# An fp16-split tanh product in a recurrent kernel: the first part from a forecast, one stage early

## The edit

Matmul `s` now takes as its 16 stationary columns the rest of tanh of stage `s` and the first fp16 part of tanh of stage `s + 1`. The first part is a rounding of tanh of a forecast: for stages 0 and 2 simply tanh of the stage before (`first_part_as_now`), for stages 1 and 3 tanh of an extrapolated `q` (`first_part_from_forecast`, with `forecast_third` and `forecast_first`). `rest_of` subtracts that first part from the true tanh, so the sum of the two is what it was. The first part's product comes out of the transpose of the stage before and is added ahead, by `with_first_part`; `q_of` adds the rest's product. The states are held in plain units: the factors sit in `step_scale`, which the sums read as an operand, and tanh, square, clips, trace and drive lose theirs. A pass of products ahead of the loop makes the first part of stage 0.

```diff
             def tanh(q, j, count):
                 act.wait_ge(q_next[j], count)
-                nc.scalar.activation(cols(tanh_sb, CHUNKS[j]), cols(q, CHUNKS[j]), ACT.Tanh,
-                                     scale=rho[:, 0:1]).then_inc(tanh_ready[j], 1)
+                nc.scalar.activation(cols(tanh_sb, CHUNKS[j]), cols(q, CHUNKS[j]), ACT.Tanh)\
+                  .then_inc(tanh_ready[j], 1)
-            def split_high(stage, parity, j, count):
+            def first_part_as_now(parity, j, count):
                 act.wait_ge(tanh_ready[j], count)
-                nc.scalar.activation(tanh_part(parity, j, 0), by_block(tanh_sb, CHUNKS[j]), ACT.Copy,
-                                     scale=STEP[stage] * 2.0 ** TANH_EXP).then_inc(high_ready[j], 1)
+                nc.scalar.activation(tanh_part(parity, j, FIRST), by_block(tanh_sb, CHUNKS[j]), ACT.Copy,
+                                     scale=TANH_SCALE).then_inc(first_ready[j], 1)
+            def first_part_from_forecast(parity, factor, forecasts, made):
+                act.wait_ge(forecast_ready, forecasts)
+                nc.scalar.activation(tanh_hat[:, :], forecast[:, :], ACT.Tanh, scale=factor)\
+                  .then_inc(hat_ready, 1)
+                act.wait_ge(hat_ready, forecasts)
+                act.wait_ge(rest_ready[NCH - 1], made)
+                for j in range(NCH):
+                    nc.scalar.activation(tanh_part(parity, j, FIRST), by_block(tanh_hat, CHUNKS[j]), ACT.Copy,
+                                         scale=TANH_SCALE).then_inc(first_ready[j], 1)
...
                     for j in range(NCH):
                         tanh(q, j, made)
-                        split_high((s + 1) % STAGES, parity, j, made)
-                    if s + 1 < STAGES:
-                        nc.scalar.activation(square[:, :], q_st[s + 1][:, :], ACT.Square, scale=rho[:, 0:1])\
-                          .then_inc(square_ready, 2 if s == 0 else 1)
-                    else:
+                        if following % 2 == 1:
+                            first_part_as_now(parity, j, made)
+                    if following == 0:
                         act.wait_ge(clipped, act.snap(now >> 2))
-                        nc.scalar.activation(square0[:, :], q_st[0][:, :], ACT.Square, scale=rho[:, 0:1])\
-                          .then_inc(square0_ready, 1)
+                    nc.scalar.activation(square[:, :], q_st[following][:, :], ACT.Square).then_inc(square_ready, 1)
+                    if following % 2 == 1:
+                        first_part_from_forecast(1 - parity, 2.0 if following == 1 else 1.5, act.snap(made >> 1), made)
...
                         if not seen[kj]:
-                            pe.wait_ge(parts_ready[kj], now)
+                            pe.wait_ge(first_ready[kj], now)
+                            pe.wait_ge(rest_ready[kj], now)
...
-            def sum_terms(s, j, now):
+            def q_of(s, j, now):
                 if j == 0:
                     dve.wait_ge(base_ready, now)
                 dve.wait_ge(product_turned[j], now)
                 out = q_st[s + 1] if s + 1 < STAGES else q_raw
-                V.tensor_reduce(by_block(out, CHUNKS[j]), summands(j), AX.X, ALU.add).then_inc(q_next[j], 1)
-            def split_low(stage, parity, j, made):
-                dve.wait_ge(high_ready[j], made)
-                axpy(tanh_part(parity, j, 1), by_block(tanh_sb, CHUNKS[j]), STEP[stage] * 2.0 ** TANH_EXP,
-                     tanh_part(parity, j, 0), ALU.subtract).then_inc(parts_ready[j], 1)
+                axpy(by_block(out, CHUNKS[j]), turned_sum(j, REST), step_scale[:, s:s + 1],
+                     by_block(base, CHUNKS[j])).then_inc(q_next[j], 1)
+            def rest_of(parity, j, made):
+                dve.wait_ge(tanh_ready[j], made)
+                axpy(tanh_part(parity, j, REST), by_block(tanh_sb, CHUNKS[j]), TANH_SCALE,
+                     tanh_part(1 - parity, j, FIRST), ALU.subtract).then_inc(rest_ready[j], 1)
...
+            def with_first_part(stage, out, z_of_stage):
+                return axpy(all_blocks(out), first_sums(), step_scale[:, stage:stage + 1], all_blocks(z_of_stage))
+            def forecast_third(made):
+                dve.wait_ge(q_next[NCH - 1], made)
+                axpy(forecast[:, :], q_st[0][:, :], -0.5, q_st[1][:, :]).then_inc(forecast_ready, 1)
+            def drive_step_of(at):
+                V.tensor_tensor(drive_step[:, :], drive_cols[:, bass.ds(at + COLS, COLS)],
+                                drive_cols[:, bass.ds(at, COLS)], ALU.subtract)
+            def less_q_of():
+                axpy(less_q[:, :], drive_step[:, :], DT, q_st[0][:, :], ALU.subtract)
+            def forecast_first(made):
+                dve.wait_ge(q_next[NCH - 1], made)
+                axpy(forecast[:, :], less_q[:, :], 1 / 3, q_st[3][:, :]).then_inc(forecast_ready, 1)
...
             def stage(s, now):
...
                 turn_product(s, 1, now)
-                if s == 1:
-                    q_sum_r1()
-                if s == 2:
-                    trace((now - 3) * (COLS // STAGES))
-                sum_terms(s, 1, now)
-                split_low(following, parity, 0, made)
+                rest_of(parity, 0, made)
+                q_of(s, 1, now)
                 if s == 0:
-                    z_of_second()
                     y_less_g0()
                     q_sum_g0()
                 if s == 1:
+                    q_sum_r1()
                     p_sum_r(1)
+                    drive_step_of((now + 2) * (COLS // STAGES))
+                if s == 2:
+                    with_first_part(3, z_rest, z_rest).then_inc(z_rest_ready, STAGES)
+                    trace((now - 3) * (COLS // STAGES))
                 if s == 3:
                     clip_p()
                     clip_q(made)
                     drive_less_p(now)
-                split_low(following, parity, 1, made)
+                rest_of(parity, 1, made)
                 if s == 0:
+                    forecast_third(made)
+                    with_first_part(1, z_first_part, z2)
                     rise_of(1)
+                    cubic_of(1, made)
+                    base_of(1, made)
                 if s == 1:
                     rise_of(2)
+                    with_first_part(2, z_first_part, z3)
+                    cubic_of(2, made)
+                    base_of(2, made)
+                    less_q_of()
+                    q_sum_r2()
                 if s == 2:
-                    z_of_last(made)
+                    forecast_first(made)
+                    z_of_last(now)
                     p_sum_q3()
+                    cubic_of(3, made)
+                    base_of(3, made)
                 if s == 3:
-                    z_of_first(steps_done)
-                    cubic_of(0, after(steps_done))
-                else:
-                    cubic_of(s + 1, made)
-                base_of(following, made)
-                if s == 1:
-                    q_sum_r2()
+                    z_of_first(now).then_inc(z_ready, STAGES)
+                    g0_of()
+                    dve.wait_ge(z_ready, now)
+                    with_first_part(0, z_first_part, z)
+                    cubic_of(0, made)
+                    base_of(0, made)
```

More of the change, by code:

```diff
@@ L65 @@
 PARTS = 2
+FIRST, REST = range(PARTS)
 SQ = 32
@@ L72 @@
 UNROLLED = 2
+TANH_SCALE = 4096.0
 COUP_EXP = 14
-TANH_EXP = 20
-STATE_EXP = COUP_EXP + TANH_EXP
 DRIVE_LOADS = 8
@@ L104, in build @@
         tanh_parts = sb("tanh_parts", [P, 2, NC, ROWS], F16)
+        turned_sums = sb("turned_sums", [P, NC, SQ])
         xb = sb("xb", [P, KT, N])
@@ L137, in build @@
         bias_sb = sb("bias_sb", [P, NC])
-        rho = sb("rho", [P, 1])
-        inv_rho = sb("inv_rho", [P, 1])
-        limits = sb("limits", [P, 4])
+        step_scale = sb("step_scale", [P, STAGES])
         states = iter(range(0, KT * N, COLS))
@@ L154, in build @@
         cubic = state()
+        base = state()
         z = state()
@@ L157, in build @@
         z3 = state()
+        z_first_part = state()
+        forecast = state()
+        drive_step = state()
+        less_q = state()
+        tanh_hat = state()
         p_st = state()
@@ L171, in build @@
         z_rest = state()
-        first = next(states)
-        terms = xb[:, :, :].rearrange("p c n -> p (c n)")[:, first:first + NC * (B + SQ)]\
-            .rearrange("p (c k) -> p c k", k=B + SQ)
         ps = ctx.enter_context(nc.psum_tensor("ps", [P, NBANK, BANK], F32))
@@ L234, in build @@
         tanh_ready = [sem(f"tanh_ready{j}") for j in range(NCH)]
-        high_ready = [sem(f"high_ready{j}") for j in range(NCH)]
-        parts_ready = [sem(f"parts_ready{j}") for j in range(NCH)]
+        first_ready = [sem(f"first_ready{j}") for j in range(NCH)]
+        rest_ready = [sem(f"rest_ready{j}") for j in range(NCH)]
+        start_ready = sem("start_ready")
+        start_done = sem("start_done")
+        start_turned = sem("start_turned")
```

(134 more changed lines are left out.)

17 lines of the change are left out of this document (7 added, 10 removed).

## What the kernel has to compute

```python
def _derivative(q, p, drive, coupling, bias):
    i_couple = jnp.tanh(q) @ coupling.T            # (8 x 1024) @ (1024 x 1024)
    dq = q - q ** 3 / 3.0 - p + drive + i_couple + bias
    dp = EPSILON * (q + ALPHA - BETA * p)
    return (dq, dp)
def _rk4_step(q, p, drive, coupling, bias):        # DT = 0.01
    dq1, dp1 = _derivative(q, p, drive, coupling, bias)
    dq2, dp2 = _derivative(q + 0.5 * DT * dq1, p + 0.5 * DT * dp1, ...)
    dq3, dp3 = _derivative(q + 0.5 * DT * dq2, p + 0.5 * DT * dp2, ...)
    dq4, dp4 = _derivative(q + DT * dq3, p + DT * dp3, ...)
    q_next = q + DT / 6.0 * (dq1 + 2 * dq2 + 2 * dq3 + dq4)
    ...                                            # p_next alike, both clipped to +-20
# x = x + attention(x); out = x + trace of q over the 512 steps
```

## Where the time went without the edit

| what | before |
|---|---|
| time, median of 3 runs (lowest to highest) | 6592.12 us (6591.44 to 6592.69) |
| profiled execution, its own time / its span | 6595.49 us / 6593.7 us |
| busy share PE, PEld, DVE, ACT | 71%, 56%, 82%, 45% |
| granted TensorE clock, mean | 0.996 |
| chain that ended last | PE 44%, DVE 37%, issue 10%, ACT 9% |
| one step (start of a stage's products at 4001.93 us to the same stage's at 4013.84 us) | 11.91 us |

### One profiled run, no edit

One profiled execution on the slowest core, in us unless ns is written; L12 is line 12 of the kernel. 1 busy time (PEld: TensorE's weight loads), 2 busy tenths in 40 slices (PEclk: granted clock), 3 DMA queues, 4 the chain that ended last, 5 costly groups with the idle time before them and its releaser, 6 DMA issues.

```text
span 6593.7 us, 580667 instructions
## 1 busy us (share of the span) xinstructions
PE 4660.9 (71%) x263499; PEld 3710.4 (56%) x263499; DVE 5404.2 (82%) x28483; ACT 2999.9 (45%) x11014; POOL 5.6 (0%) x16
## 2 busy tenths in 40 slices
PE   7986666666666666666666666666666666666666
PEld 3335555555555555555555555555555555555555
DVE  5448888888888888888888888888888888888888
ACT  3224444444444444444444444444444444444444
POOL 0000000000000000000000000000000000000000
PEclk9999999999999999999999999999999999999999
DMA  4100000000000000000000000000000000000000
GB/s 190 41 14 0 0 6 0 6 0 0 6 0 6 0 6 0 6 0 0 6 0 6 0 6 0 0 6 0 6 0 6 0 0 6 0 6 0 6 0 6
DMA packets 11596, 57.04 MB, mean 9 GB/s; under 512 B 2616, under 2 KB 2616, under 8 KB 8512
## 3 DMA queue, kind: packets, MB, share of 16 engines
q1 hardware_dynamic: 11056, 55.84, 2.1%
q10 hardware_dynamic: 528, 1.05, 0.0%
HBM read 40.11 MB, written 16.78 MB: 9 GB/s over the span
## 4 chain that ended last, share of the span: by engine, by line
PE 44%; DVE 37%; issue 10%; ACT 9%; DVEq 0%; DMA 0%; SPq 0%; ACTq 0%
PE ps L590 38%; DVE xb L764 12%; DVE xb L774 10%; DVE xb L612 6%; DVE tanh_parts L612 5%; ACT xb L417 5%; ACT tanh_parts L423 4%; DVE drive L612 2%; PE ps L504 2%; PE ps L472 1%; PE ps L490 1%; PE ps L524 1%; DVE xb L786 1%; PE ps L513 1%; DVE xb L820 1%
## 5 line engine op out<-in xcount | busy, mean ns | idle before, releaser
L590 PE MATMUL ps<-coup,tanh_parts 128*16 128x96 f16 (+1 forms) x262144 | 4231.1, 220 | 1856.0 <-DVE tanh_parts L612 1856.0
L590 PEld LDWEIGHTS ps<-coup,tanh_parts 128*16 128x16 f16 x262144 | 3531.7, 89 | 2556.1 <-DVE tanh_parts L612 2283.7
L417 ACT ACTIVATE xb<-xb,rho 128x24 f32<-128x24 f32 (+1 forms) x4098 | 1316.3, 321 | 3113.6 <-DVE xb L774 3071.2
L612 DVE SCALAR_TENSOR_TENSOR xb<-xb 128x64 f32<-128x64 f32 x9730 | 1921.6, 211 | 70.0
L764 DVE STREAM_TRANSPOSE xb<-ps 128x96 f32<-128x96 f32 (+1 forms) x4096 | 1291.8, 315 | 228.3 <-PE ps L590 117.8
L612 DVE SCALAR_TENSOR_TENSOR tanh_parts<-xb,tanh_parts 128x24 f16<-128x24 f32 (+1 forms) x4098 | 768.4, 188 | 599.3 <-ACT tanh_parts L423 599.3
L774 DVE TENSOR_REDUCE xb<-xb 128x24 f32<-128x72 f32 (+1 forms) x4096 | 1072.6, 262 | 35.1
L423 ACT ACTIVATE tanh_parts<-xb 128x24 f16<-128x24 f32 (+1 forms) x4098 | 941.1, 230 | 130.4
L442 ACT ACTIVATE xb<-xb,rho 128x64 f32<-128x64 f32 x1536 | 511.3, 333 | 0.0
L786 DVE SCALAR_TENSOR_TENSOR xb<-xb 128x64 f32<-128x64 f32 x2049 | 450.6, 220 | 0.0
L820 DVE TENSOR_TENSOR xb<-xb 128x64 f32<-128x64 f32 x1024 | 224.2, 219 | 0.0
(11 more groups left out here) (66 smaller groups left out, 801.6 us busy)
## 6 DMA issues: line engine op xcount, KB each, us to landing
xb<-in_x SPq DMA_DIRECT2D x8, 2048.0 KB, 7.8
drive<-in_x_pt SPq DMA_DIRECT2D x8, 2048.0 KB, 24.5
out_pt<-drive SPq DMA_DIRECT2D x16, 1024.0 KB, 4.4
drive<-in_coupling_t SPq DMA_DIRECT2D x8, 512.0 KB, 11.5
mask_v<-in_cond SPq DMA_DIRECT2D x8, 132.0 KB
probs<-in_wo ACTq DMA_DIRECT2D x1, 1024.0 KB, 5.9
w_qkv<-in_wq SPq DMA_DIRECT2D x1, 64.0 KB, 4.1
w_qkv<-in_wk SPq DMA_DIRECT2D x1, 64.0 KB, 5.4
```

The costliest lines, as they stand in the source:

```text
L417: nc.scalar.activation(cols(tanh_sb, CHUNKS[j]), cols(q, CHUNKS[j]), ACT.Tanh, scale=rho[:, 0:1]).then_inc(tanh_ready[j], 1)
L590: last = nc.tensor.matmul(product(s, j)[SQ * g:SQ * g + ROWS, :], tanh_parts[:, s % 2, k, :], coup[:, k, part, g, n0:n1, :].rearrange("p c ...
L612: return V.scalar_tensor_tensor(out=out, in0=a, scalar=factor, in1=c, op0=ALU.mult, op1=op1)
```

## Measured

The edit saved 7.4% of the run time.

The kernel takes 6105.57 us (median of 4 runs, 6104.75 to 6107.26), the kernel before 6592.0 us in the same comparison: a ratio of 0.926, 95% interval 0.9251 to 0.9273. It is faster by 486 us, 0.95 us for each of the 512 steps. The profiled execution has a span of 6103.3 us at a granted TensorE clock of 0.996, the same as before.

What follows compares the result with a forecast made beforehand. It took a loop through three engines as the bound: 1.04 us gained less 0.7 us paid, net 0.34 us a step, 174 us over 512 steps; 6592 - 174 + 3 = 6421, predicted as 6420 us, range 6310 to 6580.

Steps and rivals of the forecast that it cites:

- the mechanism that it named for the gain: Between second transpose and products: the high part leaves the chain from tanh to low part; the rest precedes the second sum.
- the one on the operands: On ScalarE: tanh without its scale operand takes some 0.09 us less, keeping ScalarE off the path; nothing in the sum.
- The price of the operand itself: On ScalarE, 64 columns: a Square with scale operand takes 333 ns, a Copy without it 241 ns.
- The gain from the chain: The first chunk's rest starts at about 4004.45 instead of 4004.71: 0.26 us a stage, 1.04 us a step.
- The bill on VectorE: Eight more VectorE instructions a step (55 to 63) cost about 1.3 us, of which about 0.7 us lands on the loop.
- The strongest way to the other side: Sums reading factors from memory slow down, all eight new instructions land: 0.26 us a step more, about 6725 us; slower 0.17.

## Review

### Why the prediction was right in its direction and far too small

The forecast was 6420 us, with 6310 as its lower end; 6105.57 us was measured. Its direction held, and so did the mechanism that it named for the gain; its sum, 1.04 us a step gained on the chain less 0.7 us paid on VectorE, a net of 0.34, met a measured 0.95.

The kernel is faster mainly because the way from the second transpose to the products became shorter: taking the copy out of it and putting the rest ahead of the second sum measured 0.67 and 0.71 us a step. The operands taken off brought 0.45 us more, which did not stand in the sum, and the forecasts' work took 0.88 back. Built up from the kernel before, each kernel measured:

| kernel | us | us a step against the line above |
|---|---|---|
| before | 6592.0 | |
| before, with constants in place of the scale operands | 6359.5 | -0.45 |
| with the forecasts, their sums and the rest of the change as well, but the second sum first and the rest still waiting for a copy | 6809.7 | +0.88 |
| the rest no longer waits for the copy | 6467.8 | -0.67 |
| the rest stands ahead of the second sum: the change | 6105.6 | -0.71 |

Each line's worth holds in this order; the parts act on one another.

The step that failed is the one on the operands. The prediction said that tanh without its scale operand takes some 0.09 us less, "which keeps ScalarE off the path", and put nothing for it into the sum. The size was right: a Square of 64 columns went from 333 to 244 ns, and tanh of 24 columns from 0.32 to 0.22 us. But tanh was on the path in both kernels, and this term, put at nothing, measured 0.45 us a step. In the kernel before, with the operands replaced by constants and nothing else, the time fell by 235 us: TensorE had paused inside each pass, after the first chunk's 48 matmuls, for the second chunk's low part, and the pass went from 2.06 to 1.97 us. In the kernel after, with the operand put back on tanh and square alone, it rose by 230 us: the rest waits for tanh, and the products start 0.67 us instead of 0.56 us after the second transpose. Of the 235 us in the kernel before, tanh carries some four fifths, 0.37 of 0.46 us a step: averaged over its trace, the four stages became shorter by 0.09, 0.09, 0.19 and 0.09 us, and in each of them the second chunk's low part starts 0.10 us sooner after the products. The further 0.10 us lie in the stage that has the trace and the drive sum; the clips show no gain.

The price of the operand itself was read right. The Trainium skill's page "ScalarE: Activation LUTs", in its section on what a table load costs, gives 186 ns + 0.833 ns per column with immediates and about 93 ns more for each operand read from memory; for 64 columns that is an estimate of 239 and 332 ns, and this case's trace agrees, with 241 and 333 ns.

The gain from the chain, 1.04 us a step, was undersized. It was read at one point, the start of the first chunk's rest, and the products' start did come 0.27 us earlier after the second transpose (0.56 us for 0.83), close to the forecast 0.26. That it came there only with the shorter tanh had not been seen: with the operand put back the rest started 0.33 us after the transpose, just as forecast, but the products only 0.67 us after it, since they followed the rest by 0.34 us where they had followed the low part by 0.24. Why they follow later no run shows. And the copy's absence has a second effect that was left out: VectorE had waited for it at the second chunk, 394 us in 4000, 1.17 us a step, and the new sums now stand in that place. The two steps of the chain together measured 1.38 us a step; with the 0.45 of the operands and the 0.88 paid that makes the 0.95.

The bill on VectorE, 0.7 us a step out of 1.3, was of the right size, if low: in the old order the forecasts' work, with the new factors and places of the sums, cost 0.88 us. Leaving two of the eight new sums out gave back 0.11 us of some 0.28: what stands behind the second rest is paid, what stands in the wait for tanh is not.

The strongest way to the other side, that all eight sums land and the time grows to about 6725 us, is near what happens without the shorter chain: with the forecasts and the old chain the kernel took 6809.7 us, slower than before.

### What to carry to other kernels

Before an engine is called off the path, follow each of its operations to whoever waits for it: here 0.09 us of tanh decided when TensorE could go on in the middle of a pass, and a merged row of matmuls hid that pause, which the weight loads in a narrow window showed. Work added to the engine that sets the pace is cheap where the same change removes a wait there, so place it into that wait: between the second sum and the second rest a sum was nearly free, behind the second rest it cost its whole 0.13 us. An operand that holds one value for the whole kernel is worth replacing by a constant where its operation is on the path: on tanh it was worth 0.37 us a step, on the clips, which were shortened too, nothing that can be seen.

### What the runs showed of the hardware beyond expectation

The operand is paid on VectorE too. A clip of 64 columns took 308 to 312 ns in the kernel before, with both bounds read from memory, and 187 to 188 ns in the same kernel with constant bounds, some 60 ns for each; the drive sum took 285 ns with its factor read from memory and 219 ns with a constant one, the trace 243 and 182 ns.

VectorE's loop turn is no longer hidden. Once in two steps, which is once in each run through its loop's body, it stands idle before the first transpose of the body, with no engine to wait for, and this idle time is taken to be the turn:

```profile
4005.62 0.28 DVE L791 STREAM_TRANSPOSE turned_sums<-ps 128x96 f32<-128x96 f32 x1 [0.27 <-issue]
```

0.27 us in each of some 255 turns are about 69 us of the 6106 (49.8 us were counted in 4000 us). The stage with the turn is 0.34 us longer than the same stage of the other step (2.97 and 2.63 us on average); in the kernel before, where VectorE waits for TensorE there in every step, it was only 0.07 us longer (3.01 and 2.94). What a longer loop body would bring was not tried.
